# Key turns in pairs, low parts moved, and TensorE matmuls without a result in a four-block transformer kernel

**Trace summary.** How to read it: one execution, slowest core, us unless ns; L and a number is a source line. 1 busy time by engine, 2 the same in 40 slices (tenths; PEclk the granted TensorE clock), 3 DMA queues, 4 the chain that set the end, 5 groups by cost and what they waited for, 6 DMA issues and landing times.

```text
span 343.7 us, 5973 instructions
## 1 busy us (share of the span) xinstructions
PE 250.9 (73%) x1948; PEld 169.8 (49%) x1956; DVE 223.3 (65%) x560; ACT 137.3 (40%) x257; POOL 98.3 (29%) x149
## 2 busy tenths in 40 slices
PE   1799378787899997688677877854118999999700
PEld 1589364356899943533233434333104666666500
DVE  6899986745222239898779773545745877777316
ACT  1452434024022232326656445543003776666400
POOL 6100121450022220531001005054420555666520
PEclk9999858699899999888999988896557999999865
DMA  6999999941006015700200201010124133210147
GB/s 179 301 391 393 311 343 379 360 151 57 4 27 217 29 64 173 275 2 3 87 8 0 94 3 63 2 62 34 63 75 114 50 101 98 81 49 39 38 118 248
DMA packets 36589, 43.70 MB, mean 127 GB/s; under 512 B 7371, under 2 KB 28406, under 8 KB 36560
## 3 DMA queue, kind: packets, MB, share of 16 engines
q1 hardware_dynamic: 30864, 37.18, 33.3%
q0 software_dynamic: 2640, 6.12, 4.9%
q10 hardware_dynamic: 3056, 0.02, 0.5%
HBM read 25.44 MB, written 18.94 MB: 129 GB/s over the span
## 4 chain that ended last, share of the span: by engine, by line
PE 53%; DVE 27%; issue 7%; DMA 7%; ACT 2%; POOL 2%; SPq 1%; DVEq 0%; ACTq 0%; POOLq 0%
PE ps L1254 41%; DVE arena L1075 5%; PE ps L1476 3%; PE ps L1480 3%; DVE xn L868 2%; DVE st L858 2%; DMA u_sb<-in_L_xattn_u 2%; PE ps L1644 1%; PE ps L1671 1%; DVE arena L905 1%; DVE arena L906 1%; DMA arena<-made 1%; DMA disp<-wts,sidx 1%; PE ps L1379 1%; DVE bias L1032 1%
## 5 line engine op out<-in xcount | busy, mean ns | idle before, releaser
L1254 PE MATMUL ps<-wts,arena 128*128 (+1 forms) x324 | 66.8, 344 | 1.8 <-issue 0.8
L1254 PEld LDWEIGHTS ps<-wts,arena 128*128 128x128 f16 (+1 forms) x324 | 36.3, 114 | 18.0 <-issue 1.4
L587 ACT ACTIVATE arena<-ps 128x256 f16<-128x256 f32 (+2 forms) x58 | 29.2, 505 | 33.0 <-PE ps L1644 19.1
L471 POOL TENSOR_SCALAR rs<-mv 128x2 f32<-128x2 f32 (+1 forms) x12 | 2.5, 209 | 113.0 <-DVE mv L861 112.9
L1075 DVE TENSOR_REDUCE arena<-ps 128x4 f32<-128x1024 f32 (+1 forms) x24 | 28.7, 1218 | 8.9 <-PE ps L1480 8.8
L732 ACT ACTIVATE arena<-ps 128x1024 f32<-128x1024 f32 x24 | 24.4, 1021 | 15.4 <-PE ps L1480 15.2
L559 POOL DMA_INDIRECT made<-arena x23 | 22.8, 991 | 22.8 <-ACT arena L821 22.0
L1254 PE MATMUL ps<-arena,wts 128*128 128x128 f32 x192 | 24.3, 287 | 3.5 <-DVE x_sb L938 3.5
L1254 PEld LDWEIGHTS ps<-arena,wts 128*128 128x128 f32 x192 | 23.6, 202 | 3.7 <-issue 3.7
L1254 PE MATMUL ps<-xT,sw_sb 128*128 128x512 f32 x48 | 25.3, 687 | 0.0
L1039 DVE SCALAR_TENSOR_TENSOR arena<-arena,ps 128x384 f32<-128x384 f32 x8 | 4.4, 554 | 25.1 <-ACT arena L674 25.1
(11 more groups left out here) (222 smaller groups left out, 525.8 us busy)
## 6 DMA issues: line engine op xcount, KB each, us to landing
disp<-zrow SPq DMA_DIRECT2D x9, 1040.0 KB, 9.9
wts<-in_L_ffn_W SPq DMA_DIRECT2D x16, 352.0 KB, 7.3
wts<-in_L_ffn_gate_up_proj SPq DMA_DIRECT2D x8, 512.0 KB, 3.8
arena<-made SPq DMA_DIRECT2D x12, 256.0 KB, 3.7
arena<-disp SPq DMA_DIRECT2D x23, 130.0 KB, 2.1
wts<-in_L_ffn_W SPq DMA_DIRECT2D x8, 256.0 KB, 6.9
wts<-in_L_ffn_down_proj SPq DMA_DIRECT2D x8, 256.0 KB, 4.0
xn<-disp SPq DMA_DIRECT2D x4, 260.0 KB, 3.7
```

What stands on the lines that cost most here:

```text
L587: a.activation(dst, src, ACT.Copy).then_inc(done, 1)
L1254: return t_.matmul(o, lhsT=l, rhs=r, start=start, stop=stop)
```

**Timings so far.**

| | before |
|---|---|
| time, median of 3 runs | 350.79 us (346.23 to 351.97) |
| the profiled execution | 345.44 us, span 343.7 us |
| TensorE (PE) matmuls busy | 250.9 us, 73% |
| VectorE (DVE) busy | 223.3 us, 65% |
| ScalarE (ACT) busy | 137.3 us, 40% |
| GpSimd (POOL) busy | 98.3 us, 29% |
| mean granted TensorE clock | 0.877 |
| chain that ended last | PE 53%, DVE 27%, issue 7%, DMA 7% |

**Reference program.**

```python
x = x + tanh(g_xattn[0]) * wkv(w, u, layernorm(x), ctx)          # a scan over the 256 positions
x = x + tanh(g_ffn[0])   * moe0(layernorm(x))                    # 8 experts, top 1, capacity 128, H = 352, plus a shared expert
x = x + tanh(g_xattn[1]) * mha(layernorm(x), ctx, ctx)           # 16 heads of 16, causal
x = x + tanh(g_ffn[1])   * moe1(layernorm(x))                    # 8 experts, top 2, 512 gate/up columns, biases

def moe0(xt):
    probs = softmax(xt @ Wg); eidx = argmax(probs); gate = probs[eidx]
    pos = cumsum(onehot(eidx))[eidx] - 1; keep = pos < 128
    xd[eidx * 128 + pos] = xt                                    # where keep
    oe = (silu(xd @ W1) * (xd @ W3)) @ W2
    return oe[eidx * 128 + pos] * gate * keep + (silu(xt @ sw1) * (xt @ sw3)) @ sw2
```

**Change tried.**

`shared_up` becomes callable one weight at a time, so that other work can stand between its halves. Four of the eight key turns, in pairs, move from before `shared_down(0, ...)` to between the parts of `shared_up(1, ...)`, with their copies; the first two weight splits move from there into the expert loop, and the later low and high splits move to later slots of the attention. `warm` issues bf16 matmuls of 512 columns into a PSUM bank that is overwritten before it is read: 26 ahead of the first router, 29 around the last routing steps of the attention, 39 before the second experts, and one in each of the 24 slots. The loads of weights and maxima are put in another order.

```diff
             max_rows(0)
+            max_rows(1)
             sp.wait_ge(w_lo, 3)
             weights1(5)
-            max_rows(1)
             max_rows(2)
+            max_rows(3)
             sp.wait_ge(w_lo, 6)
             weights1(6)
-            max_rows(3)
...
# ScalarE
             sh_tanh(0, 1)
+            k_evac(0)
             sh_tanh(0, 2)
-            for t in range(0, NT, 2):
-                k_evac(t)
+            k_evac(2)
...
                 oe_evac(e)
+                if e in (E - 3, E - 2):
+                    split_high(e - (E - 3))
             for m in range(HC):
                 sh_tanh(1, m)
                 if m < 2:
-                    split_high(m)
+                    k_evac(4 + 2 * m)
...
-            split_high(2)
-            split_after = {3: 3, 6: 4, 9: 5}
+            split_after = {5: 2, 9: 3, 12: 4, 15: 5}
...
# VectorE
             swiglu_shared(0, 1)
+            k_evac(1)
             swiglu_shared(0, 2)
-            for t in range(1, NT, 2):
-                k_evac(t)
+            k_evac(3)
...
                     swiglu_expert(e + 1)
+                if e == E - 1:
+                    split_low(0)
+                    split_low(1)
             for m in range(HC):
                 swiglu_shared(1, m)
                 if m < 2:
-                    split_low(m)
+                    k_evac(5 + 2 * m)
...
-            split_after = {1: 2, 4: 3, 7: 4, 10: 5}
+            split_after = {7: 2, 10: 3, 13: 4, 16: 5}
...
# TensorE
-            def shared_up(p, m):
+            def shared_up(p, m, c):
...
+            def warm(bank, count):
+                for _ in range(count):
+                    t_.matmul(ps[:, bank, :].rearrange("p (a t) -> p a t", a=4), lhsT=identb[:, :],
+                              rhs=onesb[:, :].unsqueeze(1).to_broadcast([P, 4, P]), start=True, stop=True)
             sums_back(3)
+            pe.wait_ge(x1_ok, 1)
+            warm(7, 8)
+            pe.wait_ge(var_ok, 3)
+            warm(7, 14)
             x1_turn(0)
+            warm(7, 4)
             logits0(0)
-            shared_up(0, 0)
+            shared_up(0, 0, 0)
+            shared_up(0, 0, 1)
+            x1_turn(1)
             cum0(0)
-            x1_turn(1)
             logits0(1)
+            shared_up(0, 1, 0)
             cum0(1)
-            shared_up(0, 1)
-            shared_up(0, 2)
+            shared_up(0, 1, 1)
             k_turn(0)
             k_turn(1)
+            shared_up(0, 2, 0)
+            shared_up(0, 2, 1)
+            k_turn(2)
+            k_turn(3)
             for j in range(4):
                 shared_down(0, j)
-                if j < 3:
-                    k_turn(2 * j + 2)
-                    k_turn(2 * j + 3)
...
-            for m in range(HC):
-                shared_up(1, m)
+            for m in range(2):
+                shared_up(1, m, 0)
+                shared_up(1, m, 1)
+                k_turn(4 + 2 * m)
+                k_turn(5 + 2 * m)
+            shared_up(1, 2, 0)
+            shared_up(1, 2, 1)
...
                 bank = 2 + 2 * (n % 2)
+                warm(bank, 1)
                 for a in range(2):
                     masked(bank + a, slice(0, P), causalT, nh // 2)
...
             route_c(B - 2)
+            warm(0, 8)
+            pe.wait_ge(var_ok, 8 + B)
+            warm(0, 8)
             route_x(B - 1)
+            warm(0, 3)
             route_l(B - 1)
+            warm(0, 10)
             route_c(B - 1)
...
+            warm(0, 16)
             pe.wait_ge(tab_ok, 1)
             pe.wait_ge(bias_rows, 96)
+            warm(0, 16)
+            pe.wait_ge(disp1_in, 16 * 2 * NT)
+            warm(0, 7)
```

More of the change, by code:

```diff
@@ L1335, in shared_up @@
                     pe.wait_ge(sh_ok, n - 1)
[L1336 to L1340, removed]
+                w = (sw1_sb, sw3_sb)[c]
+                for k in range(KC):
+                    last = mm(ps[:, up_bank(p, m) + c, :], w[:, k, m * P:(m + 1) * P], xT[:, k, 512 * p:512 * p + 512],
+                              k == 0, k == KC - 1)
+                if c == 1:
+                    last.then_inc(sh_ps, 1)
             def count(i, o):
@@ L1373, in k_turn @@
                     pe.wait_ge(cum0_ok, NP2)
+                elif t == NT // 2:
+                    pe.wait_ge(oe0_ok, E)
                 elif t % 2 == 0:
@@ L1437, in expert_down @@
                     pe.wait_ge(w2_in, 16 * (E + 1))
-                    pe.wait_ge(ktb_act, NT // 2)
+                    pe.wait_ge(ktb_act, 2)
                 if e >= 1:
@@ L1463, in q_turn @@
                 elif i == 1:
-                    pe.wait_ge(oe0_ok, E)
+                    pe.wait_ge(ktb_act, NT // 2)
                 elif i % 2 == 0:
```

**Predicted.** It took the clock and the waits between engines as the bound. Terms 11 - 1.8 + 0 + 4 gave about 13 us, with steadier clock in the experts 14 to 15: 336 us, range 328 to 345.

**Outcome.** The kernel now needs 3.5% less time.

The changed kernel takes 335.60 us (median of 10 runs, 333.26 to 343.54), against 350.28 us before (median of 10, 344.63 to 351.97). The ratio is 0.9654, 95% interval 0.9597 to 0.9711: faster. Executions of both kernels fall into faster and slower ones (5 of these 10 before and 2 of 10 after are slower), and the ratio compares only those within 1.5% of their kernel's fastest: 347.2 us on average before, 335.2 us after. The profiled executions took 345.44 us before and 336.1 us after, so the traces show a gain of 9.4 us of span where the medians show 14.7 us.

A forecast was written before the change was run, and what follows sets the result against it.

The forecast's parts named there:

- Key turns off the path: Before the first experts: four key turns, each pair 0.89 us and a wait for its copy, leave the path, about 5 us.
- Experts 11 us earlier, near 76 us: First expert layer: the experts, before the change at 87.22, start near 76, 11 us earlier.
- 3.5 us earlier as forecast: First expert layer's start: of 0.9, 1.6 and about 2 us counted, only some 3.5 us arrive at the second router result.
- about 3 us more: Before the first experts: half of shared_up fills the wait for the counts and 34 matmuls shorten, about 3 us more.
- rows not yet back: Start of the first experts: less than the 11 us comes if the scattered rows are not yet back; no size given.
- A little more from a steadier clock in the experts: In the experts: a steadier clock adds a little, bringing the gain from about 13 us to 14 to 15.
- 1.8 us lost behind the experts: Behind the first experts: two pairs of key turns come back there, 1.8 us lost.
- Attention unchanged: Attention: 24 matmuls cost up to 7 us; fewer half-clock spells and later low parts give back as much; counted as zero.
- the fifth assumed: Attention: PE was taken to idle a fifth of that stretch.
- The price assumed, 0.3 us each: Attention: the 24 matmuls of 512 columns cost 0.3 us each, up to 7 us.
- 4 us for the router and the first tiles: Between attention and the last experts, at half clock before: the router and the first tiles gain about 4 us.
- The slower case: If the clock falls anyway: 94 gap fillers at 0.6 us outlast the gaps, slot fillers lie on the path, near 356 us.

**Why the prediction was right, and where its sizes were off.**

The main cause of the gain is the order of the work, above all the key turns. The times in this paragraph are means of the executions within 1.5% of the fastest. The new order without any filler (a matmul without a result) took 339.6 us against 345.6 us for the kernel before in the same series, 6.0 us less. With only the key turns put back ahead of the first experts it took 342.8 us, so they carry about half of that, or more. The fillers without the new order gave 1.1 us (344.5 us), and added to it 4.4 us (335.2 us).

- **336 us, faster: right, and in part by luck.** The measured time is 335.60 us. The forecast took 14 to 15 us off the median of 350.79 us; the traces gained only 9.4 us, but from an execution of 345.44 us, and 345.44 - 9.4 is 336.0 too. So the terms that were too large, below, do not show in the sum.
- **Key turns off the path, "about 5 us": right in size, half of it by luck.** Putting them back lengthened the stretch from the shared expert's last product (`shared_down`) to the first experts by 5.2 us (12.18 against 7.00). Three pairs of turns stood between the parts of that product (the change puts one ahead of it and two behind the experts); they are 2.7 us of it, and the chain shows no wait for their copies. The rest is VectorE's queue: it has a memset of 2.62 us behind the copies, and that became free of the path too.
- **Experts 11 us earlier, near 76 us: too much.** They start 8.0 us earlier, at 79.22. The second router came 3.5 us earlier as forecast (58.69 to 55.18), and by the fillers: with them alone it came at 55.45, with the order alone at 59.24. The step that failed is the next, "about 3 us more" from the filled wait and the shortened matmuls: from there to `shared_down` it took 17.05 us instead of 16.35. The forecast let fillers ahead of the first router keep the clock in all that follows, but the clock fell at the next short gaps, and the second router's matmuls took 3.58 us instead of 1.95. In a kernel whose program is the same up to the attention they took 1.95 us in the profiled execution, and the experts started at 77.00. With 16 more fillers in those gaps the clock held, but VectorE took up the second counts late, the experts started at 78.58, and the time was 336.30 us: no faster. The forecast's caution, rows not yet back, counted only in the new order with no fillers but those in the slots: there the rows landed at 79.58 us, and the experts started at 80.85.
- **A little more from a steadier clock in the experts: right, 1.6 us.** The first expert's 24 matmuls took 4.44 us after an idle time of 3.45 us, and 2.92 us after one of 1.11 us. The new order without fillers shows the same 2.92 us, so this too came with the order.
- **1.8 us lost behind the experts: right.** From the second `shared_up` to the attention it is 1.88 us longer.
- **Attention unchanged: right.** 81.03 and 81.11 us in the traces. Leaving out the 24 slot fillers gave 337.08 us (0.9571), keeping only them 338.99 us (0.9707, against 0.972 without any). TensorE idled 19 of the 81 us before, nearer a quarter than the fifth assumed. The price assumed, 0.3 us each, was about right where they count: 11 of the 24 lie on the chain that ended last, with 0.22 to 0.54 us each and 3.5 us in all. The other 13 do not lie on it. With all fillers but the old order, though, the attention took 86.94 us.
- **4 us for the router and the first tiles: too much.** The routing stretch shrank by 0.9 us and the tiles by 1.5 us. The last router ran at full clock (1.06 us instead of 1.89), but the stretch is mostly VectorE's chain, scatters and a row load. The clock fell again while TensorE waited for the first rows, whose six weight matmuls took 2.51 us (2.77 before).

```profile
247.54 0.44 PE L1679 MATMUL ps<-ident,arena 128*128 128x128 f32 x2 [1.35 <-DMA arena<-disp]
248.77 0.57 PE L1679 MATMUL ps<-ident,arena 128*128 128x128 f32 x2 [0.78 <-DMA arena<-disp]
250.24 2.51 PE L1258 MATMUL ps<-wts,arena 128*128 x6 [0.91 <-DVE arena L1214]
```

(Timeline of TensorE in the kernel after: the idle time and what ended it stand in brackets.)

- **The slower case did not come.** The fillers around the last routing ended with their gaps, to within 0.4 us. These are pieces of the chain that ended last in the kernel after; the turn of the last rows (L1584) starts at 229.53, when VectorE had just written them (an instruction of 0.73 us from 228.74), and the 10 fillers from 231.93 end at 234.10, 0.35 us after VectorE's routing result (233.75):

```profile
226.04 3.47 PE ps L1392 x16
229.53 0.66 PE ps L1584 x4
230.19 0.65 PE ps L1392 x3
230.87 1.06 PE ps L1258 x8
231.93 2.17 PE ps L1392 x10
```

The shares were misjudged more than the sum. By the forecast's terms over half of the gain hung on the clock; but of the 10.4 us that both halves give, the order gave 6.0 alone, and 9.3 on top of the fillers. The terms that were too large are 3 us before the experts and 1.6 us behind the attention.

The price of fillers in a row, 2.17 us for 10 on the chain, agrees with the Trainium skill, "TensorE: Matmul & The Clock Gate", section "Wait — 56ns, not 53.3ns?", which gives 215.7 ns from start to start for 512 columns at full clock. Its Part 1 says that the clock has only a full and a half rate; the 16 router matmuls, 1.95 or 3.58 us, agree.

**What to carry to other kernels.**

Move work that only a later stage needs off the path of the next one, and look at what stands behind it in the other engines' queues: here 2.7 us of key turns also held back a memset of 2.6 us, and through it the residual. Fillers in the longest gaps can merely move a half-clock spell to the next short ones. Test order and fillers apart: the higher mean clock (0.939 against 0.877) suggests as the cause what carried the smaller part. With the fillers alone the clock was 0.921 in the trace, and the time 344.5 us instead of 345.6.

**What the runs showed of the hardware that was not expected.**

- The clock fell to half within the second of two idle times, of only 0.84 and 1.34 us, with few short matmuls between (0.94 from 54.2 to 54.4 us, then 0.50), though TensorE had worked from 38.3 to 52.6 us with one pause of 0.78 us.
- The same instructions ran at either level from one execution to the next: the second router took 3.58 us in the kernel after and 1.95 us in the kernel that differs only from the attention on. There the same idle times (0.85 and 1.33 us) passed at 1.00, and the clock fell at about 57.5 us (0.92 from 57 to 57.5, then 0.50), with TensorE at work since 55.28. The Trainium skill, "TensorE: Matmul & The Clock Gate", Part 1, calls the number of matmuls ahead of the rise to full clock run-variable; these two traces show the like of the fall.
- VectorE took up the second counts 2.9 us after the start of the last counting matmul in the kernel with 16 more fillers, and after 1.0 us in the kernel after. Over the eight traces it was 1.0 to 1.4 us in three and 1.8 to 3.2 us in five. In seven of them VectorE went on 0.7 to 0.9 us after the end of GpSimd's fourth scatter of the first half's rows (63.27 us, with 16 more fillers); in the eighth it went on during that scatter. That is a coincidence in time; no row shows what held it.
